# A reordered last stage and joined stage, and matmuls that nobody reads in four places of a four-layer fused kernel

**Trace summary.** The page is one execution under the profiler, slowest core; times in us unless marked ns, Lnnn a source line. Parts: engine busy times, 40 slices in busy tenths (PEclk is TensorE's granted clock), DMA queues, the critical chain, the costliest instruction groups (busy, mean ns, idle before and its releaser), DMA issues. The chain is left out here.

```text
span 2078.9 us, 41035 instructions
## 1 busy us (share of the span) xinstructions
PE 1694.7 (82%) x12128; PEld 695.5 (33%) x12128; DVE 1298.1 (62%) x2418; ACT 1139.1 (55%) x1786; POOL 665.5 (32%) x1223
## 2 busy tenths in 40 slices
PE   3588878584499989999999769997489899899567
PEld 3312112242143433433433544544223233233122
DVE  1488888574666656656662335554588788788054
ACT  1699999542055545545556433323357677677545
POOL 2555555574221221312221001104322222222354
PEclk9899999798589999999999879898779999999757
DMA  3732334257211311312210400001622112122201
GB/s 95 203 72 60 56 62 118 64 136 163 46 38 38 63 48 38 72 39 52 58 38 22 152 21 1 0 0 40 165 42 44 45 31 43 44 45 61 56 8 41
DMA packets 88548, 125.82 MB, mean 61 GB/s; under 512 B 24385, under 2 KB 59585, under 8 KB 88146
## 3 DMA queue, kind: packets, MB, share of 16 engines
q1 hardware_dynamic: 88370, 123.51, 25.1%
HBM read 75.77 MB, written 47.58 MB: 59 GB/s over the span
## 5 line engine op out<-in xcount | busy, mean ns | idle before, releaser
L995 ACT ACTIVATE q_buf<-ps 128x1024 f32<-128x1024 f32 (+1 forms) x1152 | 863.4, 823 | 535.1 <-PE ps L882 534.0
L1097 DVE TENSOR_REDUCE o_sb<-ps 128x1 f32<-128x512 f32 (+3 forms) x864 | 719.2, 866 | 288.6 <-PE ps L911 196.6
L1055 POOL TENSOR_SCALAR_AFFINE_SELECT q_buf<-q_buf 128x256 f32<-128x256 f32 x768 | 364.4, 499 | 835.3 <-ACT q_buf L995 695.9
L931 PE MATMUL ps<-q_buf,v_buf 128*9 128x512 f32 (+7 forms) x4608 | 463.6, 498 | 56.4 <-POOL q_buf L1055 54.0
L882 PE MATMUL ps<-q_buf,k_buf 49*128 49x512 f32 (+3 forms) x1536 | 325.5, 525 | 7.9 <-issue 7.9
L882 PE MATMUL ps<-q_buf 48*128 48x512 bf16 (+7 forms) x1536 | 262.1, 335 | 61.2 <-ACT q_buf L995 30.6
L1157 DVE TENSOR_SCALAR q_buf<-q_buf 128x1024 f32<-128x1024 f32 x288 | 214.7, 752 | 54.2 <-ACT q_buf L995 48.7
L882 PEld LDWEIGHTS ps<-q_buf 48*128 48x128 bf16 (+1 forms) x1536 | 76.5, 94 | 314.6 <-ACT q_buf L995 228.5
L882 PEld LDWEIGHTS ps<-q_buf,k_buf 49*128 49x128 f32 x1536 | 133.2, 191 | 137.7 <-ACT q_buf L995 66.6
L904 PE MATMUL ps<-k_buf,q_buf 48*128 48x512 bf16 (+3 forms) x768 | 119.8, 345 | 62.4 <-DVE o_sb L1097 30.9
L931 PEld LDWEIGHTS ps<-q_buf,v_buf 128*9 128x9 f32 (+1 forms) x4608 | 92.4, 96 | 233.1 <-issue 118.1
(11 more groups left out here) (171 smaller groups left out, 1557.1 us busy)
## 6 DMA issues: line engine op xcount, KB each, us to landing
q_buf<-qm_d SPq DMA_DIRECT2D x32, 384.0 KB, 6.2
qm_d<-pr_buf SPq DMA_DIRECT2D x80, 128.0 KB, 2.4
o_d<-pr_buf SPq DMA_DIRECT2D x16, 512.0 KB, 2.7
q_buf<-o_d SPq DMA_DIRECT2D x8, 1024.0 KB, 5.1
q_d<-q_buf SPq DMA_DIRECT2D x48, 128.0 KB, 1.9
k_d<-q_buf SPq DMA_DIRECT2D x48, 128.0 KB, 1.8
q_buf<-q_d SPq DMA_DIRECT2D x64, 96.0 KB
q_buf<-k_d SPq DMA_DIRECT2D x64, 96.0 KB
```

The source lines that it names most:

```text
L931: mm = nc.tensor.matmul(ps[VW * j:VW * j + V_ROWS_OUT, o_bank + half % O_BUFS, lo * P:(lo + nq) * P], v, units(i, r, j)[:, 0, off * P:(off ...
L995: nc.scalar.activation(units(i, g, WIDE * e, WIDE), ps[:, bank:bank + WIDE, :], ACT.Exp, scale=scale).then_inc(s_e, 1)
L1055: nc.gpsimd.affine_select(out=blk, in_=blk, compare_op=ALU.is_ge, fill=0.0, base=0, pattern=[[0, 2], [1, P]], channel_multiplier=-1)\
L1097: nc.vector.tensor_reduce(to, sc, AX_X, ALU.max).then_inc(s_mr, 1)
```

**Timings so far.**

| what | value |
|---|---|
| median of three runs | 2076.55 us |
| profiled execution | 2080.73 us (span 2078.9 us) |
| TensorE busy | 1694.7 us, 82% |
| VectorE / ScalarE / GpSimd busy | 62% / 55% / 32% |
| mean granted TensorE clock, whole span | 0.906 |
| granted clock, 1970 to 2000 us (last stage) | 0.50 |
| granted clock, 2020 to 2030 us / 2050 to 2060 us | 0.53 / 1.00 |
| granted clock, 520 to 580 us (start of "am") | 0.50 |
| granted clock, 1490 to 1530 us (start of "a1") | 0.50 |
| joined stage | 394 to 500 us; clock 0.63 at 400 to 420 us, then 1.00 |

**Computes.**

```python
x = x + LN(L0_attn(LN(x)))   # 16 heads of 8; scores clipped to [-10, 10]; causal softmax; output projection
x = x + LN(L0_ffn(LN(x)))    # RMS norm, latent attention (16 heads, latent 16, rotary 32), residual,
                             # RMS norm, 8 experts (top 2) and a shared one, residual
x = x + LN(L1_attn(LN(x)))   # 16 heads of 8, causal softmax, no output projection
x = x + LN(L1_ffn(LN(x)))    # P = x@U1 (128->32); H = gelu(P@V1 + b1) (32->512); Q = H@U2; Q@V2 + b2
```

**Patch.** Last stage: VectorE copies the second rank first in each step; TensorE turns the normed chunk ahead of the attention outputs. Joined stage: on GpSimd both inverses stand first in a step (the second norm's is taken one step later in program order), on VectorE the residual's addition and statistics move to the end of the step. In four ramps TensorE gets matmuls whose results nobody reads (`fill`): 14 and 2 at the start of "am" and "a1" and a half-width one behind each of the 26 pairs; 4 at the start of the stage behind "am"; 4, 6, 6, 2 and 2 in the first five steps of the last stage.

```diff
+        def fill(bank, count, columns=CH):
+            for _ in range(count):
+                nc.tensor.matmul(ps[:, bank, 0:columns], identity[:, :], w_sb["wg"][:, 0:columns],
+                                 start=True, stop=True)
...
                         if has_max:
+                            fill(s_bank0, 14 if latent else 2)
                             for g in range(ROWS_P):
-                                max_pair(0, 0, 0, 0, g, 0)
-                                max_pair(0, 0, 0, 0, g, 1)
+                                for p in range(2):
+                                    max_pair(0, 0, 0, 0, g, p)
+                                    fill(s_bank0, 1, CH // 2)
                             for g in range(LEAD):
-                                max_pair(0, 0, 0, 1, g, 0)
-                                max_pair(0, 0, 0, 1, g, 1)
+                                for p in range(2):
+                                    max_pair(0, 0, 0, 1, g, p)
+                                    fill(s_bank0, 1, CH // 2)
...
                     for c in STEPS:                       # joined stage, GpSimd
+                        if there(c + 1):
+                            inverse_rms(c + 1)
                         if there(c + 2):
                             norm1.inverse(pool, c + 2)
                         if there(c):
                             join(c, 0)
                             join(c, 1)
-                        if there(c + 2):
-                            inverse_rms(c + 2)
-                        if there(c):
                             join(c, 2)
                             join(c, 3)
...
                             copy_values(c)                # joined stage, VectorE
+                            products_q(c, 1)
                         if there(c + 2):
                             add(c + 2)
                             stats2(c + 2)
-                        if there(c):
-                            products_q(c, 1)
...
+                    fill(7, 4)                            # stage behind "am", TensorE
...
+            RAMP = {-4: 4, -3: 6, -2: 6, -1: 2, 0: 2}     # last stage, TensorE
...
                             hidden(c)
+                        if there(c + 1):
+                            turn_x(c + 1)
                         if there(c + 4):
                             turn_outputs(c + 4)
-                        if there(c + 1):
-                            turn_x(c + 1)
+                        if c in RAMP:
+                            fill(y_bank0 + 1, RAMP[c])
...
                     for c in STEPS:                       # last stage, VectorE
+                        if there(c - 1):
+                            copy_second(c - 1)
                         if there(c + 4):
                             dve.wait_ge(s_turn, c + 5)
                             norm1.stats(dve, c + 4, turned())
...
-                        if there(c - 1):
-                            copy_second(c - 1)
```

**After the run.** Change in run time: -0.4%.

The changed kernel takes 2066.1 us (median of 18 runs, 2058.07 to 2074.06) against 2074.36 us before in the same series (18 runs): a ratio of 0.996, with a 95% interval of 0.9945 to 0.9975. That is about 8 us faster, and well short of the 2047 us that was predicted. The profiled execution is 2067.3 us, span 2065.5 us, mean granted clock 0.939 (0.906 before).

What follows compares the result with a forecast made beforehand. Three of four ramps were taken as bound by TensorE's clock or a chain it lengthens. Terms -16 - 1 + 1 - 7 - 5 - 2 = -30 us gave 2046.5 us, 2047 expected, range 2034 to 2063 us.

Steps and rivals of the forecast that it cites:

- Start of the latent attention, forecast -12 us: Start of "am": 1.45 us a pair over 26 pairs, -7 us; item 0's scores at 1.00, -5 us.
- Start of the last attention, forecast 0: Start of "a1": VectorE over 90% busy in the pairs; extra fills at 0.50 cost what item 0 gains: 0.
- Stage behind the latent attention, forecast 0: Stage behind "am": it waits for a load, so 0.
- Joined stage, forecast -2 us: Joined stage: serial loop from 11.9 to about 11.3 us a step, and a shorter wait for VectorE: -2 us.
- Last stage, forecast -16 us, -1 and +1: Last stage: three 13.8 us steps become about 8.5, -16; the fourth, -1; ramp lengthened by first fills, +1.
- the 8.4 us step: Last stage: with the idle out, the chain through GpSimd binds, 8.4 us a step in the ramp.
- The unread matmuls of the last stage: Last stage: 4, 6 and 6 lie in gaps of 5 to 7 us, should raise the clock from about 1968 us.
- The strongest way to the other side: Fills stay at 2 us, overrun last-stage gaps and hold VectorE back in the attentions: about 2090 us; chance of slower 0.03.

Runs made afterwards that it cites:

- the one shown above: The changed kernel with the whole joined stage (GpSimd and VectorE) in the order of before: ratio 0.9923, median 2061.11 us; start of "am" 58.1 us.

**Why the forecast of the direction was right and that of the size wrong.**

The kernel became 8 us faster (ratio 0.996, 0.9945 to 0.9975), and about 30 us had been forecast. The main cause of what was measured: the unread matmuls at the start of the two attentions save 7 to 10 us (with them alone the kernel took 0.9965 of before, 0.9951 to 0.998, and 0.0035 of 2076 us is 7.3 us; in the two profiled executions the starts together shrank by 9.9 us); the reordered joined stage costs 7 us (108.6 us instead of 101.7; with its old orders put back in the changed kernel the ratio is 0.9923, 0.9897 to 0.9949); and the last stage gains 3 us, not 16, because its waits did not go. Added up, the stretches that were changed give -6.8 us; the whole kernel is faster by 8 us, with an interval of 5 to 11 us.

- **Start of the latent attention, forecast -12 us: right, a little too high.** Of the 12 us, 7 were for the pairs of score rows and 5 for item 0's scores. Most pairs come every 1.33 to 1.67 us instead of 1.56 to 1.88, all 26 in 40.4 us instead of 46.0 (-5.6); item 0's scores take 1.13 us a group instead of 2.08 (-4.9). The stretch went from 60.2 to 49.7 us. The mechanism is TensorE's granted clock, 0.50 there before and 1.00 from 540 us on after. It isn't safe: in two profiled executions of seven with these matmuls the stretch took 58 us, as the clock fell a second time in the middle of the pairs and item 0's scores took 2.08 us again.
- **Start of the last attention, forecast 0: right, from two terms.** The two matmuls ahead take 3.75 us at half clock and delay the first pair by 3.6 us; pairs and item 0 gain 2.9 us.
- **Stage behind the latent attention, forecast 0: close.** It gained 0.9 us.
- **Joined stage, forecast -2 us: wrong in sign, +7 us.** The failed step is the new loop put at about 11.3 us a step; it is 13.1. The estimate followed the chain over the inverses, missed that reordering one engine's list ties it to another's, and had no loss of clock in it. With GpSimd's new order alone the loop is: both inverses, ScalarE's application, VectorE's addition, statistics and then first half of the second products, second joins, multiplication: 13.1 us at a full grant. With both new, VectorE waits 4.5 us for rope matmuls that now stand ahead of its addition, TensorE waits 2.0 us for VectorE and falls to half clock: 13.1 us too. About 1.7 us of this step is the half clock itself (a matmul group on the loop took 3.67 us instead of 1.98), so an estimate from these times puts the step at 11.4 us at a full grant, near the 11.3 of the forecast; no run filled this idle to test it. With VectorE's new order alone the stage took 114.1 us. Only both old orders give 101.7.
- **Last stage, forecast -16 us, -1 and +1: -3.0 us measured.** That the half clock behind the wait for the copy is what the stage pays for was right; that the reordering would cure it was not. The failed step is that copying first takes TensorE's idle of 2.06 us out. VectorE gets to the copy only when it is done with the application and the statistics of the step before, so the wait became 2.6, 4.2 and 2.3 us. Behind the last two the clock was at half: filling four such gaps with 10 further unread matmuls kept the grant at 1.00 for 30 us and brought the stage from 114.1 to 108.3 us. The second failed term is the 8.4 us step. With the normed chunk turned first, the turn of the outputs waits for VectorE's application, and the steps are 8.6 to 10.8 us even with the clock held; in the ramp they are 9.0 to 9.6 us, and 7.9 us with the old order put back.
- **The unread matmuls of the last stage**, expected to carry its gain, carry none with the new order: without all 20 of them the stage took 113.5 us, with them 114.1. They keep the clock up in a ramp that other engines mostly bound, and save about 1 us there, less than two executions differ by. The half clock costs where TensorE is the bound, from the third step on, and there the idles undo it again.
- **The strongest way to the other side**, unread matmuls that stay at 2 us each, did not happen in the last stage: six took 5.3 us.

The Trainium skill, "TensorE: Matmul & The Clock Gate", in "HAM oscillation — how this bites in real kernels", describes a kernel whose bursts of matmuls each start cold again after a wait. The traces here agree for some waits: the products with the first low-rank factor take 2.07 us behind idles of 2.1, 2.3 and 4.2 us, and about 1.1 us when the gap is filled. Behind one idle of 2.6 us they took 1.13 us, so such a wait did not always cost the clock.

VectorE's application of the norm is part of what lengthens the step: its four instructions take 2.94 us while GpSimd adds and multiplies, and 1.11 us a step later beside a short inverse. The Trainium skill, "GPSIMD Engine Reference", in "1. Specifications", says that GpSimd shares its SBUF interfaces with VectorE, with contention for VectorE's instructions in a 2-port mode or with two SBUF inputs. The 2.94 against 1.11 us fit that; no run here changed it alone, and none shows the mode.

**What to carry to other kernels.**

In a pipeline over several in-order engines, moving one step in one engine's list changes which loop over all engines is the longest. Walk the whole loop for each moved step, through what stands ahead of it on every engine, before you price it: here each of two plausible moves cost at least 7 us alone. Unread matmuls paid here where TensorE ran cold on the path of a whole stretch (10.6 us at the start of the latent attention) and where they filled the very gaps behind which the clock had fallen (5.9 us in the last stage). Ahead of a part that other engines mostly bound they bought nothing that could be measured, and a later idle of 2 us can take the clock back.

**What the runs showed of the hardware that was not expected.**

The clock also fell without a long idle right before. In the changed kernel a group that takes 1.16 us takes 1.94 at 2045.04 us, with 0.69 us of idle 2 us earlier, and is back at 1.14 us by 2048.74; the run with the filled gaps has one such stretch too. TensorE's timeline of the changed kernel:

```profile
2042.93 1.12 PE L1982 MATMUL ps<-q_buf,w_u1r 128*128 128x512 f32 x2 [0.69 <-ACT q_buf L2037]
2043.99 1.12 PE L2006 MATMUL ps<-w_b,q_buf 1*128 1x512 f32 x2
2045.04 1.94 PE L2010 MATMUL ps<-w_v2r,q_buf 128*128 128x128 f32 x8
2046.91 1.90 PE L1998 MATMUL ps<-q_buf,w_u2q 128*32 128x512 f32 x8
2048.74 1.14 PE L1991 MATMUL ps<-q_buf,w_v1q 32*128 32x512 f32 x8
```

And an idle of the same 2.0 us did not always cost the clock: behind the join's wait of 2.03 us in the joined stage the next groups took 1.06 and 1.98 us in one step (479.70 us) and 1.06 and 3.67 us in another (453.46 us). What tells the two apart stays open. At the start of the latent attention the clock fell in two executions behind an idle of 0.97 us between two pairs (at 558.93 us in the one shown above), and in the changed kernel the same idle of 0.97 us left it at full.
